# Attention start-up of an adaLN block: order of the loads, waits of the first projections, and place of four modulation rows

### What is the reference?

```python
mod = (_silu(L0_c) @ L0_wmod).reshape(L0_c.shape[0], 6, 1, -1)
sa, ca, ga, sb, cb, gb = (mod[:, 0], mod[:, 1], mod[:, 2], mod[:, 3], mod[:, 4], mod[:, 5])
ga = (2 * (ga >= 0) - 1) * jnp.maximum(jnp.abs(ga), 0.25)   # gb the same
h = _layernorm(x) * (1 + ca) + sa
x = x + ga * attention(h, Wq, bq, Wk, bk, Wv, bv, Wg, bg, Wo, bo)
h = _layernorm(x) * (1 + cb) + sb
x = x + gb * ffn(h, ...)
# attention: q, k, v, g are projections of h with a bias; q and k are rotated, then elu + 1;
# per chunk of 64 tokens: S += k^T v, Z += sum k, out = sigmoid(g) * (q S) / (q Z + 1e-6); then Wo, bo
```

### Which lines change?

The staging slots become five: the three thirds of `scratch`, one made of the tiles `x2` and `xres` together, and one made of four tiles (`blocks`, two of `state`). Loads are issued in another order, with biases and tables between the weights; step (-1, 0) goes ahead of `prepare(0)`. Ahead of the first transposed tile TensorE multiplies sa and ca only; ga and cb come between steps (0, 0) and (0, 1), sb and gb between steps (0, 1) and (1, 0), and so do their evacuations on VectorE. For tile 0 each projection waits for its own split. ga, cb, sb and gb all use the slot `x2_xres`.

```diff
--- before.py
+++ after.py
...
@@ -70,8 +70,8 @@
 
 
 
+    step(-1, 0)
     prepare(0)
-    step(-1, 0)
     step(-1, 1)
     prepare(1)
     step(0, 0)
...
 
+        by_chunk = lambda ap: ap.rearrange("p (c n) -> p c n", n=D)
+        stage = {f"scratch{i}": [by_chunk(scratch[:, i * KC * D:(i + 1) * KC * D])] for i in range(3)}
+        stage["x2_xres"] = [x2_both[:], xres_both[:]]
+        stage["blocks_state"] = [by_chunk(t[:].rearrange("p g e -> p (g e)")[:, 0:D])
+                                 for t in (blocks[0], blocks[1], state[0][0], state[1][0])]
+
         bank = [psum[:, i] for i in range(4)]
...
         c_in, small_in = sem("c_in"), sem("small_in")
-        stage_in = [sem(f"stage_in{s}") for s in range(NSTAGE)]
+        stage_in = {s: sem(f"stage_in_{s}") for s in stage}
...
@@ -268,14 +274,11 @@
 
         MODS = ["sa", "ca", "ga", "sb", "cb", "gb"]
         jobs = ["sa", "ca", "k", "v", "q", "g", "ga", "o", "cb", "sb", "gb"]
+        slot = {"sa": "scratch0", "ca": "scratch1", "k": "scratch2", "v": "x2_xres", "q": "blocks_state",
+                "g": "scratch0", "ga": "x2_xres", "o": "blocks_state", "cb": "x2_xres", "sb": "x2_xres", "gb": "x2_xres"}
         mod_no = {n: i for i, n in enumerate(x for x in jobs if x in MODS)}
         split_no = {n: i for i, n in enumerate(x for x in jobs if x not in MODS)}
         copies_before = {n: 4 * i for n, i in mod_no.items()}
-
-        parts = [jobs[:6], jobs[6:-1], jobs[-1:]]
-
-        slot = {n: i % NSTAGE for i, n in enumerate(jobs[:-1])}
-        slot["gb"] = NSTAGE - 1
         uses = {n: sum(slot[x] == slot[n] for x in jobs[:i + 1]) for i, n in enumerate(jobs)}
 
         def slot_free(eng, n):
...
         def slot_in(eng, n):
-            eng.wait_ge(stage_in[slot[n]], 16 * uses[n])
-
-        mod_bank = [psS[:, 0], psS[:, 1], psN[:, 0], psN[:, 1]]
+            eng.wait_ge(stage_in[slot[n]], 16 * len(stage[slot[n]]) * uses[n])
+
+        def pieces(n):
+
+            c = 0
+            for ap in stage[slot[n]]:
+                yield slice(c, c + ap.shape[1]), ap
+                c += ap.shape[1]
+
+        mod_bank = {"sa": psS[:, 0], "ca": psS[:, 1], "ga": psN[:, 0], "cb": psN[:, 1], "sb": bank[2][:], "gb": bank[3][:]}
 
         wT = {n: io[f"w{n}"].rearrange("(p c) n -> p c n", c=KC) for n in wnames}
...
@@ -302,31 +312,38 @@
                 def load(n):
                     slot_free(sp, n)
                     src = wmod[MODS.index(n)] if n in MODS else wT[n]
-                    sp.dma_start(stage[slot[n]].rearrange("p (c n) -> p c n", c=KC), src).then_inc(stage_in[slot[n]], 16)
+                    for cs, ap in pieces(n):
+                        sp.dma_start(ap, src[:, cs]).then_inc(stage_in[slot[n]], 16)
 
                 def prepare(part):
                     if part == 0:
                         sp.dma_start(cT[:], io["c"]).then_inc(c_in, 16)
-                        for n in parts[0][:NSTAGE]:
+                        for n in ("sa", "ca", "k", "v"):
                             load(n)
-
+                        for n, bt in (("k", bias_k), ("v", bias_v), ("q", bias_q), ("g", bias_g)):
+                            if n in "qg":
+                                load(n)
+                            sp.dma_start(bt[:], io[f"b{n}"].partition_broadcast(P)).then_inc(small_in, 16)
+                            if n == "k":
+                                sp.dma_start(cos_t[:], io["cos"]).then_inc(small_in, 16)
+                                sp.dma_start(sin_t[:], io["sin"]).then_inc(small_in, 16)
+                    elif part == 1:
                         sp.dma_start(proj[:, 0:KC * RW].rearrange("p (c n) -> p c n", c=KC),
                                      io["wr"].rearrange("(p c) n -> p c n", c=KC)).then_inc(small_in, 16)
-                        for n, bt in (("k", bias_k), ("v", bias_v), ("q", bias_q), ("g", bias_g)):
-                            sp.dma_start(bt[:], io[f"b{n}"].partition_broadcast(P)).then_inc(small_in, 16)
+                        sp.dma_start(group_mask[:], io["mask"]).then_inc(small_in, 16)
                         sp.dma_start(mod["gabo"][:, 0, :], io["bo"].partition_broadcast(P)).then_inc(small_in, 16)
-                        sp.dma_start(cos_t[:], io["cos"]).then_inc(small_in, 16)
-                        sp.dma_start(sin_t[:], io["sin"]).then_inc(small_in, 16)
-                        sp.dma_start(group_mask[:], io["mask"]).then_inc(small_in, 16)
-                        for n in parts[0][NSTAGE:]:
-                            load(n)
-                    elif part == 1:
-                        for n in parts[1] + parts[2]:
-                            load(n)
+                        load("ga")
+                        load("o")
+                    elif part == 2:
+                        load("cb")
+                        load("sb")
                     elif part == 3:
+                        load("gb")
+                        sp.wait_ge(mod_mm, mod_no["gb"] + 1)
+                        sp.dma_start(xres[0], x_t[0, 0]).then_inc(xres_in[0], 16)
                         sp.wait_ge(mod_ready, copies_before["gb"] + 4)
                         for bb in range(B):
-                            sp.dma_start(scr["gb"][:, bb, :], x2[bb][:]).then_inc(gb_out, 16)
+                            sp.dma_start(scr["gb"][:, bb, :], x2[bb]).then_inc(gb_out, 16)
 
...
                         wait_tile(sp, h2_done, j, b, 3)
                         sp.dma_start(scr["h2"][bl, jl][:, 0:D], h2[bl]).then_inc(h2_out[bl], 16)
-                    if real(j, b, 1):
+                    if real(j, b, 1) and real(j, b, 2):
                         jl, bl = lag(j, b, 1)
                         wait_tile(sp, x2_done, j, b, 3)
-                        sp.dma_start(xres[bl][:], x_t[bl, jl]).then_inc(xres_in[bl], 16)
+                        sp.dma_start(xres[bl], x_t[bl, jl]).then_inc(xres_in[bl], 16)
                     if real(j, b, 3):
                         jl, bl = lag(j, b, 3)
...
                         nc.scalar.activation(cS[:], cT[:], ACT.Silu).then_inc(csilu_act, 1)
-                    for n in parts[part] if part < 2 else []:
-                        if n not in MODS:
-                            slot_in(act, n)
-                            nc.scalar.copy(w_hi[n][:], stage[slot[n]].rearrange("p (c n) -> p c n", c=KC))\
-                                .then_inc(hi_done, 1)
-                    if part == 0:
+                    for n in {0: "kvqg", 2: "o"}.get(part, ""):
+                        slot_in(act, n)
+                        for cs, ap in pieces(n):
+                            last = nc.scalar.copy(w_hi[n][:, cs], ap)
+                        last.then_inc(hi_done, 1)
+                    if part == 1:
                         act.wait_ge(small_in, 144)
                         nc.scalar.copy(wr_hi[:], proj[:, 0:KC * RW].rearrange("p (c n) -> p c n", c=KC))\
...
-                    if part == 2:
-                        return
-                    part = min(part, 2)
                     if part == 0:
                         dve.wait_ge(csilu_act, 1)
                         nc.vector.tensor_copy(c_silu[:], cS[:].unsqueeze(3).broadcast_to((P, KC, B, P // B)))\
                             .then_inc(csilu_ready, 1)
-                    for n in parts[part]:
+                    for n in [["sa", "ca", "k", "v"], ["q", "g"], ["ga", "o", "cb"], ["sb", "gb"]][part]:
                         if n in MODS:
                             modulation(n)
                         else:
                             dve.wait_ge(hi_done, split_no[n] + 1)
-                            nc.vector.tensor_tensor(w_lo[n][:], stage[slot[n]].rearrange("p (c n) -> p c n", c=KC),
-                                                    raw(w_hi[n][:]), ALU.subtract).then_inc(lo_done, 1)
-                    if part == 0:
+                            for cs, ap in pieces(n):
+                                last = nc.vector.tensor_tensor(w_lo[n][:, cs], ap, raw(w_hi[n][:, cs]), ALU.subtract)
+                            last.then_inc(lo_done, 1)
+                    if part == 1:
                         dve.wait_ge(csilu_act, 2)
                         nc.vector.tensor_tensor(wr_lo[:], proj[:, 0:KC * RW].rearrange("p (c n) -> p c n", c=KC),
                                                 raw(wr_hi[:]), ALU.subtract).then_inc(csilu_ready, 1)
                         dve.wait_ge(csilu_ready, 2)
                         dve.wait_ge(const_ready, 6)
-                    dve.wait_ge(mod_ready, 4 * sum(n in MODS for x in parts[:part + 1] for n in x))
+                    if part in (2, 3):
+                        dve.wait_ge(mod_ready, 8 * part)
 
                 def modulation(n):
...
@@ -547,7 +563,7 @@
                     dve.wait_ge(mod_mm, m + 1)
                     if m:
                         dve.wait_ge(mod_ready, 4 * m)
-                    src = bank[2][:] if n == "gb" else mod_bank[m % 4]
```

(69 more changed lines are left out.)

### What did one profiled run look like?

The page is one execution under the profiler, slowest core; times in us unless marked ns, Lnnn a source line. Parts: engine busy times, 40 slices in busy tenths (PEclk is TensorE's granted clock), DMA queues, the critical chain, the costliest instruction groups (busy, mean ns, idle before and its releaser), DMA issues.

```text
span 989.4 us, 12087 instructions
## 1 busy us (share of the span) xinstructions
PE 905.7 (92%) x4416; PEld 666.7 (67%) x4416; DVE 513.7 (52%) x829; ACT 203.6 (21%) x349; POOL 326.3 (33%) x285
## 2 busy tenths in 40 slices
PE   3678999999999999677899999989999989999976
PEld 1256788888888887566676676667577666666664
DVE  3758888888878877527542232212233122134355
ACT  2211222222222222123111221201222111122100
POOL 0224767777776755410000211111220130121100
PEclk8789999999999999679999999989999999999999
DMA  8800311121221111548326886867688794784473
GB/s 305 284 1 17 101 65 65 64 74 64 87 93 64 53 65 54 189 151 314 113 43 221 292 251 207 282 214 266 216 281 287 229 318 187 240 278 151 131 287 143
DMA packets 65131, 166.81 MB, mean 169 GB/s; under 512 B 12353, under 2 KB 12993, under 8 KB 64449
## 3 DMA queue, kind: packets, MB, share of 16 engines
q1 hardware_dynamic: 51328, 121.94, 34.9%
q10 hardware_dynamic: 8640, 31.46, 8.6%
q0 software_dynamic: 5120, 12.85, 5.9%
HBM read 140.25 MB, written 25.97 MB: 168 GB/s over the span
## 4 chain that ended last, share of the span: by engine, by line
PE 48%; DVE 3%; issue 2%; ACT 1%; DMA 1%; DVEq 0%; ACTq 0%
PE psum L99 34%; PE psum L1511 8%; PE psum L1531 4%; PE psum L1497 1%; DVE rows L1249 1%; DMA rows<-in_ws 1%; ACT area L1159 1%; PE psum L1519 0%; DVE area L1254 0%; DVE acc L1274 0%; DVE acc L1266 0%; DVE acc L1280 0%; ACT L1152 0%; DVE wx_dn L1330 0%; PE psum L1486 0%
## 5 line engine op out<-in xcount | busy, mean ns | idle before, releaser
L99 PE MATMUL psum<-area 128*128 128x512 f32 x1584 | 389.6, 402 | 29.9 <-DVE area L1254 14.4
L99 PEld LDWEIGHTS psum<-area 128*128 128x128 f32 x1584 | 299.2, 192 | 112.7 <-issue 46.9
L99 PE MATMUL psum<-area,hT 128*128 128x512 f32 x768 | 198.7, 408 | 3.0 <-DVE hT L687 1.8
L99 PEld LDWEIGHTS psum<-area,hT 128*128 128x128 f32 x768 | 142.5, 192 | 38.0 <-issue 2.4
L1126 POOL DMA_INDIRECT x_scratch<-ye,row_of_slot x32 | 45.7, 1429 | 324.4 <-DVE ye L1296 232.3
L1249 DVE TENSOR_TENSOR rows<-sil,psum 128x512 f32<-128x512 f32 x44 | 30.2, 687 | 147.9 <-PE psum L99 142.1
L1511 PE MATMUL psum<-wx_gu,xs 128*64 128x352 f32 x512 | 79.3, 462 | 0.0
L396 POOL TENSOR_TENSOR scratch<-scratch,sin_t 128x512 f32<-128x512 f32 x32 | 52.8, 1649 | 54.5 <-DVE scratch L613 43.0
L1511 PEld LDWEIGHTS psum<-wx_gu,xs 128*64 128x64 f32 x512 | 35.3, 137 | 39.7 <-issue 39.7
L1266 DVE SCALAR_TENSOR_TENSOR acc<-psum,sig,acc 128x512 f32<-128x512 f32 x48 | 36.0, 750 | 50.0 <-PE psum L99 50.0
L1152 ACT ACTIVATE sil<-psum 128x512 f32<-128x512 f32 x44 | 26.3, 598 | 162.8 <-PE psum L99 162.8
(11 more groups left out here) (147 smaller groups left out, 1083.6 us busy)
## 6 DMA issues: line engine op xcount, KB each, us to landing
area<-h2T_scratch ACTq DMA_DIRECT2D x12, 2048.0 KB, 8.8
wx_gu<-in_wg_x SPq DMA_DIRECT2D x32, 704.0 KB, 6.6
wx_gu<-in_wu_x SPq DMA_DIRECT2D x32, 704.0 KB, 8.8
wx_dn<-in_wd_x SPq DMA_DIRECT2D x32, 512.0 KB, 6.3
h2T_scratch<-h2T SPq DMA_DIRECT2D x16, 512.0 KB, 2.9
scratch<-in_wmod SPq DMA_DIRECT2D x6, 1024.0 KB, 5.9
wx_dn<-in_wd_x SPq DMA_DIRECT2D x32, 192.0 KB, 7.5
rows<-in_x SPq DMA_DIRECT2D x16, 256.0 KB, 3.3
```

The source lines that it names most:

```text
L99: last = nc.tensor.matmul(out, l, r, start=n == 0, stop=n == len(passes) - 1)
```

### What were the times without the change?

| | |
|---|---|
| time, median of 3 runs (lowest to highest) | 990.79 us (990.02 to 991.01) |
| the profiled execution: its own time / its span | 991.33 us / 989.4 us |
| mean granted TensorE clock | 0.960 |
| PE / DVE / ACT / POOL busy, share of the span | 92% / 52% / 21% / 33% |
| PE busy, 0 to 10, 10 to 20, 20 to 30, 30 to 40, 40 to 50 us | 2.92, 6.87, 0.00, 7.49, 7.97 us |
| granted clock in the same stretches | 1.00, 0.97, 0.50, 0.68, 1.00 |
| PE busy, 120 to 160 us and 160 to 390 us | 40.00 and 230.00 us (no gap) |

### What happened to the run time?

The kernel needs nearly the same time, 0.42% more.

| | before | after |
|---|---|---|
| time, median of 10 runs (lowest to highest) | 990.53 us (989.51 to 991.09) | 994.26 us (992.45 to 998.95) |
| ratio after / before, 95% interval | | 1.0042 [1.0029, 1.0056] |
| the profiled execution: its own time / span | 991.33 / 989.4 us | 994.87 / 992.9 us |
| K bias of tile 0 / 1 / 2 added at | 53.50 / 74.30 / 97.08 us | 36.37 / 68.51 / 101.46 us |

The ratio is not the quotient of the two medians, which is 1.0038. The K bias is VectorE's addition of the bias to the projection K; its moment marks how far each tile has come.

What follows compares the result with a forecast made beforehand. Only the start-up changes, TensorE being gapless afterwards, so the time moves with the third tile's K bias on VectorE: -17 us at tile 0, +10 and +10 at two boundaries, +3 us in sum; 993.8 us, range 989.0 to 998.0.

Steps and rivals of the forecast that it cites:

- Gain at tile 0: Start-up: K of tile 0 starts near 31 us, its bias comes near 36.5 instead of 53.50 us, 17 us earlier.
- the forecast's reason: Tile 0: K waits for hT, behind ScalarE's split of g and tile 1's statistics, whose rows arrive at 27 to 28.5 us.
- First boundary: End of g to next K bias: ga 3.7, load 5.0, cb, then a last term; about 16.5 instead of 6.3 us, 10 more.
- the two alternatives of the forecast for this last term: End of the first boundary, after cb's matmuls: either K, 3.3 us, or cb's evacuation.
- Second boundary: Up to tile 2's K bias: sb 3.7, load 5.0, gb 3.7 to 5, gb's evacuation 4.4; about 18 instead of 8.4 us.
- the forecast's way of adding: Boundaries: matmuls, a load landing of at least 5.0 us with TensorE standing still, and a last K or evacuation, summed in sequence.
- The other side: Start-up: queue keeps a higher rate, first K at full clock, bias at 31 us, waits meet no low clock; 987 us.

### Why the prediction came close, and which of its steps missed

The forecast was 993.8 us, slower, as the sum of -17 us at tile 0 and +10 us at each of two tile boundaries. Measured were 994.26 us against 990.53 us before (ratio 1.0042 [1.0029, 1.0056]), and at the K bias of tile 2, which VectorE adds, the sum read -17.1 + 11.3 + 10.2 = +4.4 us.

- **Main cause.** The new order pays out 17.1 us at tile 0 (K bias at 36.37 instead of 53.50 us) and takes back 21.5 us by tile 2, because the modulation rows ga, cb and sb, which used to be made ahead of the tiles, now stand on the path between them, and two rows, cb and gb, wait for a load (5.33 and 5.27 us) that can't be issued while the buffer is still read for the row ahead. These waits decide the sign, the second above all: with sb and cb each in a buffer of its own, the path from tile 0 to tile 2 is 9.2 us shorter and the kernel takes 985.93 us, 0.9954 [0.9936, 0.9972] of the kernel before; with sb alone moved it takes 986.20 us, 0.9952 [0.9939, 0.9966]; with cb alone moved it stays slower, 993.61 us, 1.0030 [1.0014, 1.0047]. The other 12.3 us (55.89 - 43.58 us) stay without any load wait. By the traces they are the matmuls and evacuations of ga, cb and sb and VectorE's split of o, which all stood ahead of tile 0's K bias before, and some 0.9 us from a new wait of 2.73 us for the state sum; no run took these apart.
- **Gain at tile 0: size right, reason partly wrong.** The forecast had the rows of tile 1, on whose statistics VectorE works ahead of K, arrive at 27 to 28.5 us by a queue rate of 284 to 305 GB/s, K start near 31 us at the low clock, and its bias wait for K. In fact the queue moved 379 GB/s from 10 to 20 us (314 before), the statistics of tile 1 ran at 26.47 us straight behind VectorE's split of v, K started at 29.79 us, and its bias at 36.37 us waited for VectorE's splits of q, g and the router weights, which end at 36.3 us. Two errors cancelled, an earlier start and a different engine as the last one: that the 17 us fit is in part luck. With the first projections put back to wait for all four splits the kernel took 998.63 us, with the bias at 41.01 us: there the forecast's reason would have been the true one.
- **First boundary: 11.3 us, not 10.** The forecast had about 16.5 us from the end of g to the K bias of tile 1 (6.3 us before). It took 17.4 us: ga 3.4, the wait 5.3, cb 5.2, most of it at the low clock, and 3.5 us for K. K's matmuls end at 68.42 us and cb's last copy on VectorE at 68.16, so the two alternatives of the forecast for this last term came out level. Mis-sized were the wait, 5.3 instead of 5.0 us, and cb, 5.2 where 3.7 to 5 were given; ga took less than its 3.7. What the forecast left out is the work beneath the wait: it added TensorE's stretches only. That gives the length of the boundary, but not what the standstill costs. Removing the wait gained 3.1 to 3.4 us, though K of tile 1 started 8.0 us sooner, since VectorE's chain (ga, the split of o, cb) is nearly as long: 10.9 us without a pause, from 55.14 to 66.00 us, in the kernel with both buffers moved.
- **Second boundary: 10.2 us, 10 forecast.** The forecast had 18 us from the end of tile 0's numerators to the K bias of tile 2, where 8.4 stood before, and 18.5 were measured: sb 3.6, wait 5.3, gb 5.1 partly at the low clock, its evacuation 4.5. Here the forecast's way of adding holds: VectorE had only the copies of sb to do and idled 7.31 us, and moving sb's buffer made this boundary 7.0 us shorter, the gap and the lost clock together.
- **The other side.** The forecast's way to 987 us was a faster queue and full clock, with the K bias of tile 0 at 31 us. The queue was faster, but VectorE's in-order splits took the gain; what does lead to about 986 us is a second staging buffer at the second boundary.

What stays open: of the 17.1 us at tile 0, 4.6 belong to the projections' own waits, and no run splits the other 12.5 between the shorter list of rows, the order of the loads and their buffers. The lag of 4.4 us at tile 2 is 3.5 us at the end of the span; 0.4 us of the 0.9 went in the attention's last tiles and the rest in the feed-forward part, for reasons that no run shows.

### What carries over to other kernels?

Before moving start-up work between pipeline steps, list which buffer each load uses and which instruction frees it: here two consumers of one buffer, back to back on the same engine, left it standing for a full landing, 5.3 us, and this made the change a loss. What such a wait costs is read from the other engines: it was worth 7.0 us where VectorE was idle below it and about 3 us, less a new wait later, where VectorE was busy. An earlier start of a projection is worth something only up to the moment when the in-order engine that evacuates it is free: K of tile 0 started 6.3 us sooner without the wait for all splits, and its bias came 4.6 us sooner.

### What did the runs show of the hardware?

GpSimd's first product of tile 0 took 3.31 us in the changed kernel while VectorE formed low halves beside it, and the sum behind it 2.12 us; before, the same two took 1.27 and 1.26 us, with no split beside them. The splits themselves were held up too: the two halves of v, 128x1024 each, took 2.29 and 2.28 us, as long as all of k with 128x2048 (2.29 us), and two chunks of q took 3.07 us where GpSimd worked beside them and the next two 1.28 us. The times alternate: k's split ends at 22.13 us, GpSimd's product at 23.26, the first half of v at 24.33, GpSimd's sum at 25.46, the second half of v at 26.54. As an estimate from these rows, VectorE lost 2.3 us at v and 1.8 us at q by it, in the very chain that sets the K bias of tile 0. From the changed kernel's timeline of POOL, 0 to 110 us:

```profile
19.95 3.31 POOL L445 TENSOR_TENSOR rows<-xhat,mod_ca 128x512 f32<-128x512 f32 x1 [14.32 <-DVE mod_ca L581]
23.34 2.12 POOL L447 TENSOR_TENSOR rows<-rows,mod_sa 128x512 f32<-128x512 f32 x1
```

and from its timeline of DVE, 0 to 122 us:

```profile
22.04 2.29 DVE L549 TENSOR_TENSOR area<-x,area 128x1024 fp32r<-128x1024 f32 x1
24.26 2.28 DVE L549 TENSOR_TENSOR area<-xres,area 128x1024 fp32r<-128x1024 f32 x1
...
29.64 3.07 DVE L549 TENSOR_TENSOR area<-blocks,area 128x512 fp32r<-128x512 f32 x2
32.64 1.28 DVE L549 TENSOR_TENSOR area<-state,area 128x512 fp32r<-128x512 f32 x2
```

The same product in the kernel before, from its timeline of POOL, 0 to 80 us:

```profile
34.03 1.27 POOL L428 TENSOR_TENSOR rows<-xhat,mod_ca 128x512 f32<-128x512 f32 x1 [0.66 <-DVE xhat L660]
```

The Trainium skill, "SBUF — State Buffer", section "Who interferes with whom", says that a VectorE instruction with two SBUF inputs contends with a GpSimd instruction that reads SBUF, and that the ports they share are an exclusive lock; these durations and their alternation agree with it, though no run here took one of the two away.

The waits of 5.33 and 5.27 us were for 1 MB in two pieces, issued 0.4 us apart on a queue that moved nothing else then. The Trainium skill, "DMA: Bandwidth & Descriptors", section "Anatomy of one DMA — SWDGE (gpsimd) path", gives a fixed 2.0 us plus the bytes at 436 GB/s, an estimate of 4.4 us for 1 MB, for transfers issued from GpSimd; these were issued from the sync engine, and the measured waits are 0.9 us longer, about 0.4 us of which is the later issue of the second piece.

Behind a wait of 2.75 us on TensorE the clock was lower: in the kernel with cb in its own buffer the 12 matmuls of Q took 5.02 instead of 3.06 us, and the granted clock from 70 to 90 us was 0.84, where the changed kernel's was 1.00. In the kernel before, a projection behind a wait of 1.64 us at 99.26 us took 4.59 us, with another wait of 1.75 us nine us ahead of it and a granted clock of 0.89 from 90 to 105 us. The two lines, each from its kernel's busy times by stretch (columns: PE, PEld, DVE, ACT and POOL busy with counts, granted clock, DMA share, GB/s), first with cb in its own buffer:

```profile
70.00:90.00 20.00, 14.45 (x56) 9.31 (x55) 13.38 (x21) 3.00 (x6) 6.69 (x6) 0.84 0.16 52
```

and the changed kernel:

```profile
70.00:90.00 20.00, 15.73 (x75) 10.80 (x73) 15.54 (x23) 4.21 (x7) 9.08 (x8) 1.00 0.15 47
```

With weights, biases and tables issued ahead and only the last weight gated, the queue moved 379 GB/s from 10 to 20 us, where 314 GB/s were moved before; which of the differences in the list of loads does it, no run shows. The changed kernel's busy times by stretch:

```profile
10.00:20.00 10.00, 7.26 (x14) 2.77 (x12) 5.29 (x10) 3.90 (x3) 0.05 (x1) 0.98 1.03 379
```
